# A fused vision-text layer: other token chunks for the shared experts' up products, some of them moved into attention, and identity products ahead of the images

### What does this kernel compute?

```
h   = concat(patches(x) @ Wp.T + b + pos, txt)        # 8 x (64 + 77) tokens, C = 256
n   = layernorm(h)
q,k = softplus(gelu(n @ w1 + b1) @ w2 + b2)           # per head, 16 heads of 16
v,g = gelu(n @ v_w + v_b), gelu(n @ g_w + g_b)
h   = h + (linear_attention(q, k, v) * g) @ p_w + p_b
m   = layernorm(h)
y   = sum over the top 2 of 8 experts: w_e * (silu(m @ W1[e]) * (m @ W2[e])) @ W3[e]
y  += (silu(m @ Ws1) * (m @ Ws2)) @ Ws3               # shared experts, HS = 704
out = h + y                                           # 1128 tokens
```

### Which lines change?

Four things change together. The token chunks of the shared up products become 256, 512 and 360 tokens (tiles 0 to 1, 2 to 5, 6 to 8), and buffers and banks follow. Tiles 0 and 1 are normalised and turned in pair 2, and units 0 to 2 run inside pairs 2 and 3, the other units of chunk 0 right behind. The split of the shared weights moves from the pairs into the first projections, on ACT ahead of results 10 and 14. PE does identity products, whose results nobody reads, ahead of the three image transposes.

```
-SW = 384
+SW = 512
+TILES = (0, 2, 6, 9)
...
+        SHARED_AT = (10, 14)
...
+        IN_PAIRS = 3
...
+        UPS = [(m, 0) for m in (KS - 1, *range(KS - 1))] + [(KS - 1, 1), (0, 1), (1, 1), (KS - 1, 2)]
+        UPS += [(m, 1) for m in range(2, KS - 1)] + [(m, 2) for m in range(KS - 1)]
...
             for n, (c, w, m) in enumerate(P1):
+                if n == SHARED_AT[0]:
+                    act.wait_ge(ld_ws, 16 * 5)
+                    act.wait_ge(ws_z, 2)
+                if n in SHARED_AT:
+                    shared_high(SHARED_AT.index(n))
...
             for i in range(1, len(SPLITS)):
                 split(i)
+                if i == 2 * len(SPLITS) // NCH - 1:
+                    shared_low(0)
+            shared_low(1)
...
+            def spin(n, bank):
+
+                for _ in range(n):
+                    pe.matmul(ps[:, bank, C:C + P], ident[:, :], ident[:, :], start=True, stop=True)
...
             for q, f in enumerate(XORDER):
                 if q % 2 == 0:
+                    spin((10, 6, 6)[q // 2], TI - 1)
                     pe.wait_ge(*((xr_d, 1), (xr_d, 2), (xr_a, 1))[q // 2])
...
+                if gp == 2:
+                    pe.wait_ge(sp_y, UT)
+                    shared_up(0)
...
+            gram(TI - 1)
+            project(1)
+            sums(B - 2)
+            sums(B - 1)
+            shared_up(1)
+            spread(B - 2)
+            spread(B - 1)
+            shared_up(2)
+            mixed(TI - 1)
+
+            mix_turn(TI - 2)
+            project(TI - 2)
             pe.wait_ge(at_m3, B)
...
+            shared_up(3)
             pe.wait_ge(at_g, 3 * TI)
...
+            shared_up(4)
+            for i in range(TILES[1], TILES[2]):
+                turn2(i)
+            shared_up(5)
             mix_turn(TI - 1)
...
+            shared_up(6)
+            mix_turn(TI)
             project(TI - 1)
...
+            project(TI)
+            shared_up(7)
+            for i in range(TILES[2], TF):
                 turn2(i)
...
+            shared_up(8)
             pe.wait_ge(pads, 9)
...
+            shared_up(9)
+            shared_up(10)
             for i in range(TF):
                 logits(i)
...
+            shared_up(11)
+            shared_up(12)
```

More of the change, by code:

```diff
@@ L143, in fused_layer @@
         s0 = at[0]
-        q1s = nc.alloc_sbuf_tensor_at("q1s", [P, 4, CW], F32, offset=s0)
+        at[0] += TILES[1] * ROW * 4
+        q1s = nc.alloc_sbuf_tensor_at("q1s", [P, 4, CW], F32, offset=at[0])
         spy = place("spy", [P, 3, 2 * C])
         spa = place("spa", [P, 3, 2 * C])
-        over = [s0, s0 + TF * ROW * 4 + 2 * SW * 4 + 64]
+        over = [s0, at[0]]
         xn2 = place("xn2", [P, TF, ROW], where=over)
         sil = place("sil", [P, 2, SW], where=over)
-        at[0] = max(at[0], over[0])
         wTlg = nc.alloc_sbuf_tensor_at("wTlg", [P, KC, C], F32R, offset=at[0])
@@ L175, in fused_layer @@
         posb = place("posb", [P, C])
-        hsT = place("hsT", [P, NCH, KS, SW], where=[hs0, at[0]])
-        assert hs0 + KS * SW * 4 <= w0
+        hsT = place("hsT", [P, KS * T], where=[hs0, at[0]])
+        assert hs0 + KS * TILES[1] * P * 4 <= w0
         over = [hs0, at[0]]
@@ L182, in fused_layer @@
         sl_xTl = place("sl_xTl", [P, 2, C], F32R, where=over)
-        assert over[0] <= hs0 + KS * SW * 4
+        assert over[0] <= hs0 + KS * TILES[1] * P * 4
         sl_s = place("sl_s", [P, 2, H], where=over)
@@ L188, in fused_layer @@
         sl_y = place("sl_y", [P, 2, C], where=over)
+        assert over[0] <= hs0 + KS * TILES[2] * P * 4
         tokb = nc.alloc_sbuf_tensor_at("tokb", [P, C], F32, offset=at[0])
@@ L226, in fused_layer @@
         upto = place("upto", [P, E], where=after)
-        dg = place("dg", [P, SLOTS])
-        own = place("own", [P, SLOTS])
+        dg = place("dg", [P, SLOTS], where=after)
+        own = place("own", [P, SLOTS], where=after)
         cb = place("cb", [P, 3, KC])
@@ L240, in fused_layer @@
         tail = place("tail", [P, SLOTS, ROW - C])
-        twice = place("twice", [P, SLOTS])
+        twice = place("twice", [P, SLOTS], where=after)
         gate = place("gate", [P, SLOTS])
@@ L341, in fused_layer @@
         BIASES = 7
[L342 to L347, removed]
+        IN_PAIRS = 3
+        UPS = [(m, 0) for m in (KS - 1, *range(KS - 1))] + [(KS - 1, 1), (0, 1), (1, 1), (KS - 1, 2)]
+        UPS += [(m, 1) for m in range(2, KS - 1)] + [(m, 2) for m in range(KS - 1)]
+        LOGITS = tuple(UPS.index((KS - 1, c)) for c in range(NCH))
         CHUNK_DONE = (KS, 2 * KS + 1, 3 * KS)
@@ L351, in fused_layer @@
         TURN2 = (4, 5)
+        TURN2_AHEAD = (2, 3)
         RANKS = P
         G_FIRST = 2
-        FIRST, EARLY = 2 * (TI - 2), 2 * (TI - 1)
         DOWN = (6, 7, 4, 5)
@@ L364, in chunk, with chunk_of, hs, bank_of @@
         def chunk(c):
-            return slice(c * SW, min((c + 1) * SW, T))
+            return slice(TILES[c] * P, min(TILES[c + 1] * P, T))
+        def chunk_of(i):
+            return sum(i >= t for t in TILES[1:])
+        def hs(c):
+            return hsT[:, KS * chunk(c).start:KS * chunk(c).stop].rearrange("p (m t) -> p m t", m=KS)
+        def bank_of(v):
+            return 4 if v < IN_PAIRS else 2 * ((v - IN_PAIRS) % 2)
+        def turned2(i):
+            return ps[:, TURN2[i % 2], 0:C].rearrange("p (k c) -> p k c", k=KC)[:, :, 0:rows_of(i)]
+        def tile_cols(x, i):
+            return x[:, :, i * P:i * P + rows_of(i)]
+        PAIR01 = ps[:, 7, :].rearrange("p (a k c) -> p a k c", a=2, k=KC)
+        def cols01(x):
+            return x[:, :, 0:2 * P].rearrange("p k (a c) -> p a k c", a=2)
         def hidden(m):
@@ L568, in _ @@
                                    ALU.subtract, ALU.mult).then_inc(xn_p, 1)
+            pool.wait_ge(emb, TI)
+            pool.wait_ge(w_t, 7)
+            pool.memset(ws12[:, 0, :, HS + E:KS * P], 0.0).then_inc(ws_z, 1)
+            pool.memset(ws12[:, 1, :, HS:KS * P], 0.0).then_inc(ws_z, 1)
             pool.wait_ge(ld_hb, 32)
@@ L665, in mix_copy, with shared_high @@
                 act.activation(xsT[:, 0:n, :], ps[:, 6, 0:n * C].rearrange("p (a c) -> p a c", c=C), ACT.Copy).then_inc(xs_c, 1)
+            def shared_high(n):
+                act.activation(ws12h[:, n, :, :], ws12[:, n, :, :], ACT.Copy).then_inc(ws_h, 1)
             for n, (c, w, m) in enumerate(P1):
+                if n == SHARED_AT[0]:
[3 more added lines that the diff above has]
+                    shared_high(SHARED_AT.index(n))
                 if n == 0:
@@ L689, in _ @@
                 act.activation(g[:, u, :], g[:, u, :], ACT.Gelu).then_inc(pg_c, 1)
-            def shared_high(n):
-                act.activation(ws12h[:, n, :, :], ws12[:, n, :, :], ACT.Copy).then_inc(ws_h, 1)
             def deviations(i0, i1):
@@ L700, in x2_copy @@
             def x2_copy(i):
-                n = rows_of(i)
                 act.wait_ge(n2_t, i + 1)
-                act.activation(x2Th[:, :, i * P:i * P + n], ps[:, TURN2[i % 2], 0:C].rearrange("p (k c) -> p k c", k=KC)[:, :, 0:n],
-                               ACT.Copy).then_inc(n2_c, 1)
+                act.activation(tile_cols(x2Th, i), turned2(i), ACT.Copy).then_inc(n2_c, 1)
             def silu_up(v):
@@ L711, in silu_up @@
                     act.wait_ge(s_h, v - 1)
-                act.activation(sil[0:r, v % 2, 0:w], ps[0:r, PAIR[v % 2], 0:w], ACT.Silu).then_inc(s_sil, 1)
+                act.activation(sil[0:r, v % 2, 0:w], ps[0:r, bank_of(v), 0:w], ACT.Silu).then_inc(s_sil, 1)
             def high12(e):
@@ L722, in _ @@
             act.preload_act_table_set("natural_log_exp_and_others")
-            for gp in range(TI):
-                nxt = SOFT_OF[gp + 1] if gp + 1 < TI else ()
+            for gp in range(TI - 1):
+                if gp == 2:
+                    act.wait_ge(n2_t, 2)
+                    act.activation(cols01(x2Th), PAIR01, ACT.Copy).then_inc(n2_c, 2)
+                nxt = SOFT_OF[gp + 1]
                 for v in nxt[0:2]:
                     soft(v)
-                if 1 <= gp < TI - 1:
+                if gp >= 1:
                     mix_copy(gp - 1)
@@ L731, in _ @@
                 if gp == 1:
[L732 to L735, removed]
-            act.preload_act_table_set("sqrt_and_others")
-            deviations(0, FIRST)
-            for i in range(FIRST):
-                x2_copy(i)
[L740 to L760, removed]
+                    act.preload_act_table_set("sqrt_and_others")
+                    deviations(0, TILES[1])
+                    act.preload_act_table_set("natural_log_exp_and_others")
+            act.preload_act_table_set("silu_and_others")
+            act.wait_ge(sp_q, UT)
+            for v in range(IN_PAIRS):
+                silu_up(v)
+            mix_copy(TI - 2)
+            act.preload_act_table_set("sqrt_and_others")
+            deviations(TILES[1], TILES[2])
+            act.preload_act_table_set("silu_and_others")
+            silu_up(3)
```

(212 more changed lines are left out.)

18 lines of the change are left out of this document (4 added, 14 removed).

### What does the profiler show before the change?

How to read it: one execution, slowest core, us unless ns; L and a number is a source line. 1 busy time by engine, 2 the same in 40 slices (tenths; PEclk the granted TensorE clock), 3 DMA queues, 4 the chain that set the end, 5 groups by cost and what they waited for, 6 DMA issues and landing times.

```text
span 312.8 us, 5343 instructions
## 1 busy us (share of the span) xinstructions
PE 268.9 (86%) x1689; PEld 244.6 (78%) x1690; DVE 166.0 (53%) x389; ACT 135.1 (43%) x246; POOL 72.5 (23%) x95
## 2 busy tenths in 40 slices
PE   2359989999999689798999999399999999999940
PEld 2247978899889569698999876289999999999820
DVE  0046598547768585545657689334434333434236
ACT  2122465469566513535266870034444444444300
POOL 9503000091000100000004888102322222322210
PEclk9999999999999697899999999789999999999995
DMA  6985108507533794698000222502222222220057
GB/s 188 203 199 216 44 18 250 178 0 263 177 60 34 243 277 65 130 301 289 0 2 23 102 85 80 85 21 69 85 66 70 62 67 62 67 76 11 2 178 265
DMA packets 46262, 36.09 MB, mean 115 GB/s; under 512 B 24706, under 2 KB 41827, under 8 KB 46228
## 3 DMA queue, kind: packets, MB, share of 16 engines
q1 hardware_dynamic: 41900, 24.45, 29.0%
q0 software_dynamic: 3280, 8.78, 8.6%
q10 hardware_dynamic: 1064, 2.62, 2.7%
HBM read 25.02 MB, written 12.42 MB: 120 GB/s over the span
## 4 chain that ended last, share of the span: by engine, by line
PE 61%; DMA 15%; POOL 7%; DVE 7%; issue 5%; ACT 2%; SPq 1%; ACTq 1%; POOLq 0%; DVEq 0%
PE ps L1582 16%; PE ps L1600 9%; PE ps L1499 8%; POOL slot_dram L595 7%; PE ps L1328 7%; DMA xst<-in_x_dram 5%; PE ps L1337 4%; PE ps L1293 4%; DMA mix_dram<-ogr 4%; PE ps L1590 3%; DMA xs<-mix_dram 2%; DMA yb<-y_dram 2%; PE ps L1430 2%; PE ps L1547 2%; PE ps L1380 1%
## 5 line engine op out<-in xcount | busy, mean ns | idle before, releaser
L603 POOL DMA_INDIRECT y_dram<-sl_y,idx x25 | 24.6, 985 | 77.3 <-ACT sl_y L793 77.3
L595 POOL DMA_INDIRECT slot_dram<-xn,posu x18 | 23.5, 1304 | 69.9 <-DVE posu L1145 64.7
L1582 PE MATMUL ps<-w12h,sl_xTh 128*128 x100 | 35.1, 351 | 0.4 <-DVE sl_xTl L1161 0.4
L1194 DVE TENSOR_TENSOR sl_hTl<-ps,sl_hTh 128x384 fp32r<-128x384 f32 x25 | 13.9, 558 | 37.5 <-ACT sl_hTh L787 37.5
L1582 PE MATMUL ps<-w12l,sl_xTh 128*128 x100 | 33.0, 330 | 0.0
L1582 PE MATMUL ps<-w12h,sl_xTl 128*128 x100 | 32.9, 329 | 0.0
L793 ACT ACTIVATE sl_y<-ps,gate 128x256 f32<-128x256 f32 x25 | 11.9, 475 | 41.9 <-PE ps L1600 41.9
L1566 PE MATMUL ps<-ws,hsT 128*128 128x256 f32 (+3 forms) x108 | 26.9, 394 | 0.0
L1499 PE MATMUL ps<-x2Th,ws12h 128*128 128x384 f32 (+1 forms) x72 | 25.5, 354 | 0.0
L1499 PE MATMUL ps<-x2Tl,ws12h 128*128 128x384 f32 (+1 forms) x72 | 24.5, 340 | 0.0
L1566 PEld LDWEIGHTS ps<-ws,hsT 128*128 128x128 f32 (+3 forms) x108 | 18.7, 186 | 7.3 <-issue 5.3
(11 more groups left out here) (238 smaller groups left out, 677.4 us busy)
## 6 DMA issues: line engine op xcount, KB each, us to landing
w<-in_L_ffn_W_dram SPq DMA_DIRECT2D x16, 352.0 KB, 5.5
slot_dram<-empty POOLq DMA_DIRECT2D x1, 3250.0 KB, 14.6
sl_x<-slot_dram SPq DMA_DIRECT2D x25, 128.0 KB, 2.1
w<-in_L_ffn_W_dram SPq DMA_DIRECT2D x8, 256.0 KB, 3.9
ws<-in_L_ffn_Ws_dram SPq DMA_DIRECT2D x2, 704.0 KB, 8.8
hb<-h_dram SPq DMA_DIRECT2D x1, 1024.0 KB
mix_dram<-og SPq DMA_DIRECT2D x8, 128.0 KB
xs<-mix_dram SPq DMA_DIRECT2D x8, 128.0 KB, 2.0
```

The lines of the kernel that those rows point to most:

```text
L595: pool.indirect_dma_start(out=slot_dram, out_offset=bass.IndirectOffsetOnAxis(ap=posu[0:n, j, i:i + 1], axis=0), in_=xn2[0:n, i, :], in_of ...
L603: pool.indirect_dma_start(out=y_dram, out_offset=bass.IndirectOffsetOnAxis(ap=idx[:, s:s + 1], axis=0), in_=sl_y[:, s % 2, :], in_offset=N ...
L1194: dve.tensor_tensor(sl_hTl[:, j, :], ps[:, 4 * j + 2, 0:KH * P], sl_hTh[:, j, :], ALU.subtract).then_inc(sl_hl, 1)
L1582: ins = pe.matmul(ps[:, 4 * j + n, 0:H], x[:, j, k * P:(k + 1) * P], w[:, at12], start=(k == 0 and w is w12hf and x is sl_xTh), stop=(k == ...
```

### How fast was the old version?

| What | Number |
|---|---|
| measured, median of 3 (lowest to highest) | 316.21 us (314.67 to 316.54) |
| the profiled execution's own time, its span | 314.57 us, 312.8 us |
| PE, DVE, ACT busy | 268.9 us, 166.0 us, 135.1 us |
| PE busy and granted clock, 100 to 120 us | 15.77 us, 0.76 |
| the same, 130 to 140 us | 9.08 us, 0.83 |
| last gated mix of the last pair starts (DVE) | 123.51 us |
| rank products start (PE, L1534) | 157.83 us |
| slot addresses ready (DVE, posu L1145 starts) | 166.65 us |
| first scatter (POOL, L595) in the chain | 167.71 us |
| first transposes of a slot (PE, L1547) | 200.06 us |

### Faster or slower?

Run time went up by 3.2%.

The changed kernel took 326.09 us (median of 4, 324.32 to 326.49) against 315.79 us for the kernel before: a ratio of 1.0318, 95% interval 1.0267 to 1.0369. It is slower by 10.3 us. Ratios and intervals are taken from undisturbed runs alone, so they can differ a little from the quotient of the medians. The profiled executions have spans of 324.5 and 312.8 us, 11.7 us apart.

A forecast was written before the change was run, and what follows sets the result against it. Routing was taken to set the end: PE's chain of waits until slot addresses are ready, then a fixed 145 us from the first scatter. 316.2 - 1.5 + 4.8 - 0.5 = 319 us, range 313 to 323.

The forecast's parts named there:

- The side: Whole kernel: slower, 319.0 us predicted; chances 0.44 slower by over 1%, 0.38 within 1%, 0.18 faster by over 1%.
- The front: Image products at the start: identity products win part of about 2.2 us lost to a slow PE, -1.5 us.
- The wait in the projections: First projections: ACT waits for shared weights, so PE's unit 14 slips from 58.0 to about 62.3 us: +4.3, perhaps 1 more.
- The sum: Whole kernel: 316.2 - 1.5 + 4.8 - 0.5 = 319 us.
- The pairs and the up units: Last two pairs through the rank products: gains and losses put at 0 us, plus or minus 2.
- the last mix should come some 3.5 us earlier: Last two pairs: units 0 to 2 fill waits ahead of project and the VectorE split leaves; some 3.5 us earlier.
- The other side of that stage: Before the ranks: thirteen units instead of eleven, turns of tiles 6 to 8 uncovered behind unit 7, 3 to 4 us plus clock.
- A fixed 145 us: Behind the first scatter, which starts at 167.71 us: scatter, slots and combine take a fixed 145 us.

The follow-up runs named there:

- With PE kept busy: Changed kernel plus 56 identity products, results unread, between the first seven shared down tiles and the first slot's transposes: 327.29 us, ratio 1.0395.

### Why was the prediction half right?

The forecast was 319.0 us, 313 to 323; 326.09 us was measured, outside that range. The side was right, the size was not.

The main cause of the measured outcome, and its largest single cost, is ACT's wait for the shared weights in the first projections: 5.4 of the 11.7 us between the two profiles. ACT had to split them before it evicted result 10, stood 5.77 us until the load had landed at 58.04 us, and PE, out of free banks, stood 3.79 us and lost some 1.6 us more at the lower clock; the projections took 27.1 us instead of 21.8. With the split moved behind the load alone, the kernel took 318.14 us instead of 326.09, and the first slot of the experts came 4.8 us sooner. With the split alone put into the kernel before, that took 319.46 us instead of 315.62.

- **The front, forecast -1.5 us: right.** The first 24 image products fell from 7.71 to 5.42 us, and the first projection product came 1.9 us sooner.
- **The wait in the projections, forecast +4.3 us and about 1 us of clock: right.** It was 3.79 us and 1.6 us. The load landed 2.4 us earlier than the 60.4 us of the forecast, but PE, with the faster front, also ran out of banks 2.0 us earlier, so the difference held. The sum then took 4.8 us for the two, and not the 5.3 us of its own working. In other profiles with the split in that place the wait was 3.9 to 5.4 us.
- **The pairs and the up units, forecast 0 us, plus or minus 2 (taken as -0.5 in the sum): wrong.** From the first gate product to the products that rank the tokens they cost 6.3 us. The step that failed is the gain: "the last mix should come some 3.5 us earlier", taken as a gain of the whole stage. Counted from the first gate product, the last gated mix did come 2.2 us earlier, but the path did not lead through it: the product behind it on PE that projects the mix of the pair before ("project") needs tiles 4 and 5, and their store waited behind ten loads of expert weights, one issue alone 5.75 us. PE then waited 0.60, 0.96 and 0.69 us and ran that project at a granted clock of 0.55, in 3.48 us. So up to the end of that project the stage was 1.2 us longer than before, where a gain of 3.5 us was forecast. With those loads put behind the mix it was 2.7 us shorter than before, and the kernel took 322.19 us.
- **The other side of that stage, thirteen units instead of eleven ahead of the ranks and uncovered turns of tiles 6 to 8, forecast 3 to 4 us plus clock: about right.** From the project to the rank products it took 5.2 us more. PE idled 2.96 and 0.82 us at the turns, and was busy 2.8 us longer in that stretch, which the forecast did not price by itself. With one unit put ahead of the turns the idle time of 2.96 us became 0.24, and that stretch 1.3 us shorter; the kernel took 320.72 us, of which the edit explains no more than these 1.3 us.
- **"A fixed 145 us" behind the first scatter: off by 2.3 us.** It was 145.1 us before and 147.4 us after in the two profiles, 2.3 us of it between the first slot's transposes and the fourth slot. This reads as scatter of the clock and not as the change's: with the split behind its load alone, and PE idle as long ahead of the slots, those slots took 13.9 us, and 14.0 us before. With one profile per kernel it is not shown for the other runs.

With all three repairs (the split behind its load, a unit ahead of the turns, the expert weights behind the mix) the kernel took 312.22 us, 1.1% less than before (ratio 0.9888, 0.9844 to 0.9932). So three placements turned a change that gains a little into one that loses 3%. From the first gate product to the rank products this kernel needs 0.6 us more than the kernel before (3.1 us less up to the project of tiles 4 and 5, 3.7 us more behind it): with the loads out of the way that stage is near the forecast 0 us. How much each kept part gives was not measured, nor whether the kernel before would gain as well from later loads of the expert weights.

### What carries over to other kernels?

Before work moves earlier, look up in the trace when its input lands, the last and smallest piece included: an in-order engine that waits for it holds up everything behind it, here evictions that freed PE's banks. A stage made shorter pays only up to the next transfer on its path, so ask what else its queue and the DMA engines carry at the new moment. And a chain of statistics, table load and norms needs matrix work placed ahead of its result, not behind it, though here that was worth only 1.3 us.

### What did the hardware show?

The issue of one store held SP's queue for 5.75 us behind some 3.5 MB of loads (5.6 to 5.9 us in all four profiles with this order), where the same store's issue took 0.94 us without them (0.93 us with all three repairs). In the kernel before, with 4.3 us between the last load's issue and the store's, it took 3.06 us. The Trainium skill (DMA: Bandwidth & Descriptors, Queues, rings and completion order) says that SP's transfers share one row of rings, in which each DMA engine takes descriptors in ring order. The traces agree: SP's stores came out late behind SP's own loads, and in time when the loads were moved. No run separates the queue from the DMA engines, whose busy share was 1.06 from 114 to 118 us: the loads were not tried on another queue.

The price of the clock behind an idle stretch is not fixed. With PE idle for 7.5 to 7.7 us ahead of the slots, the time from the first slot's transposes to the fourth slot was 16.3 us in the changed kernel (granted clock 0.65), 16.1 us with the three edits together (0.66), and 13.9 (0.81), 13.9 and 13.7 us with one of them each; with 4.8 us of idle time, in the kernel before, 14.0 us (0.79). With PE kept busy it was 12.0 us, at a granted clock of 1.00. The slow products start every 0.43 us instead of every 0.23, at a granted clock of 0.50, which is 1.2 GHz of the full 2.4. The Trainium skill (TensorE: Matmul & The Clock Gate, What's actually happening) calls the number of slow products at a kernel's start variable from run to run. The 2.4 us between like kernels here, behind an idle stretch in mid-kernel, are in line with that.

An identity product in f32 of 128 columns shows as two records of 0.11 us, 0.23 us together, at the full clock (56 of them in 12.77 us, granted clock 1.00).
